# Attention with the side work of TensorE in smaller pieces and a fifth pair's bias added by matmul

**Profiler page.** How to read it: one execution, slowest core, us unless ns; L and a number is a source line. 1 busy time by engine, 2 the same in 40 slices (tenths; PEclk the granted TensorE clock), 3 DMA queues, 4 the chain that set the end, 5 groups by cost and what they waited for, 6 DMA issues and landing times.

```text
span 1753.9 us, 29893 instructions
## 1 busy us (share of the span) xinstructions
PE 1432.8 (82%) x8692; PEld 803.0 (46%) x8692; DVE 1240.2 (71%) x1932; ACT 1133.0 (65%) x1632; POOL 712.4 (41%) x954
## 2 busy tenths in 40 slices
PE   4577739999999999999999999996149999999632
PEld 2245513333333333333333333332049999999621
DVE  1244527787788787788788887886248888888587
ACT  2344318887787787787787787875048887888500
POOL 3122100014343352452543533435736777777700
PEclk8788778998998898898998998988569999999855
DMA  9654375222225222352322322222476666666399
GB/s 211 238 184 173 132 157 71 65 70 48 56 70 106 60 66 59 71 105 51 86 55 49 85 51 60 70 45 54 142 154 184 190 189 185 192 189 190 104 317 269
DMA packets 156867, 212.83 MB, mean 121 GB/s; under 512 B 39684, under 2 KB 132324, under 8 KB 156612
## 3 DMA queue, kind: packets, MB, share of 16 engines
q1 hardware_dynamic: 134040, 166.29, 36.9%
q0 software_dynamic: 14656, 32.39, 6.1%
q10 hardware_dynamic: 8064, 12.85, 2.2%
HBM read 139.46 MB, written 73.29 MB: 121 GB/s over the span
## 4 chain that ended last, share of the span: by engine, by line
PE 49%; issue 19%; DVE 10%; ACT 7%; DMA 7%; POOL 6%; SPq 2%; POOLq 0%; DVEq 0%; ACTq 0%
PE ps L1369 12%; PE ps L1352 10%; DVE sbias L1051 8%; PE ps L1453 8%; PE ps L1463 8%; ACT prob L831 7%; DMA yt<-y_dram 3%; PE ps L1382 3%; PE ps L1357 2%; POOL rows L725 2%; PE ps L1358 2%; POOL y_dram L742 1%; PE ps L1398 1%; PE ps L1442 1%; DMA strip<-pos_of 1%
## 5 line engine op out<-in xcount | busy, mean ns | idle before, releaser
L1051 DVE TENSOR_TENSOR sbias<-ps,bias 112x896 f32<-112x896 f32 x672 | 703.8, 1084 | 204.2 <-PE ps L1352 174.8
L831 ACT ACTIVATE prob<-sbias 112x896 f32<-112x896 f32 x672 | 631.0, 949 | 220.7 <-DVE sbias L1051 186.4
L1369 PE MATMUL ps<-prob,vst 112*32 112x448 f32 x3136 | 405.5, 591 | 5.5 <-ACT ob L818 4.1
L1352 PE MATMUL ps<-qst,kst 49*112 49x448 f32 x1568 | 315.2, 451 | 91.9 <-DVE sbias L1051 45.2
L1352 PEld LDWEIGHTS ps<-qst,kst 49*112 49x112 f32 x1568 | 130.0, 181 | 418.8 <-DVE sbias L1051 188.2
L742 POOL DMA_INDIRECT y_dram<-yv,xb x219 | 265.0, 1210 | 112.2 <-issue 74.1
L725 POOL DMA_INDIRECT rows<-rw,idx x224 | 211.8, 946 | 82.5 <-issue 70.7
L660 POOL TENSOR_TENSOR ob<-ob,bc 128x448 f32<-128x448 f32 x56 | 62.8, 1142 | 376.7 <-DMA bc<-r_dram 376.7
L1453 PE MATMUL ps<-x_r,w1c 128*128 128x384 f32 x584 | 168.4, 349 | 0.5 <-DMA w1c<-w_dram 0.5
L1463 PE MATMUL ps<-h_r,w2c 128*128 128x384 f32 x584 | 168.0, 348 | 0.5 <-ACT yc L898 0.5
L1212 DVE TENSOR_TENSOR h_l<-hs,h_r 128x768 fp32r<-128x768 f32 x146 | 140.6, 963 | 15.6 <-DVE h_r L1210 0.5
(11 more groups left out here) (188 smaller groups left out, 1654.2 us busy)
## 6 DMA issues: line engine op xcount, KB each, us to landing
w1c<-w_dram SPq DMA_DIRECT2D x73, 512.0 KB
qst<-q_parts SPq DMA_DIRECT2D x168, 112.0 KB
xb<-rows SPq DMA_DIRECT2D x73, 193.5 KB, 3.3
q_parts<-qp SPq DMA_DIRECT2D x56, 224.0 KB, 2.0
bc<-r_dram SPq DMA_DIRECT2D x56, 224.0 KB
yt<-y_dram SPq DMA_DIRECT2D x28, 448.0 KB, 8.2
xt<-in_x ACTq DMA_DIRECT2D x28, 224.0 KB, 3.8
xr<-in_x SPq DMA_DIRECT2D x28, 224.0 KB, 3.3
```

What stands on the lines that cost most here:

```text
L831: nc.scalar.activation(prob[:, q % PSLOTS, 2 * hp:2 * hp + 2, :], src, ACT.Exp).then_inc(exp_done, 1)
L1051: nc.vector.tensor_tensor(sbias[:, slot], ps[0:KC, BANKS[slot]:BANKS[slot] + 2, 0:QT], bias_rows(qt, r).unsqueeze(1).broadcast_to([KC, 2, ...
L1352: mm = nc.tensor.matmul(ps[0:KC, BANKS[slot] + e, 0:QT], kst[b % 2][rows_e, pair, r * KC:(r + 1) * KC], qst[rows_e, n % 2, pair, :], start ...
L1369: mm = nc.tensor.matmul(ps[j * VW:(j + 1) * VW, 4, 0:QT], vst[b % 2][:, r, GRP * g + j, :], prob[:, q % PSLOTS, j, :], start=(r == 0), sto ...
```

**Old kernel.**

| what | value |
|---|---|
| median of 3 runs | 1763.75 us (1762.63 to 1769.31) |
| profiled execution, its own time | 1755.7 us |
| its span in the profile | 1753.9 us |
| PE, DVE, ACT, POOL busy | 82%, 71%, 65%, 41% of the span |
| mean granted TensorE clock | 0.877 of full |
| DVE's bias addition | 672 times, mean 1084 ns |
| exponential, source in SBUF / in PSUM | 672 and 112 times, mean 949 / 905 ns |
| the router's logits | 16 matmuls in a row, every second tile |
| places of the rows | 833.05 to 833.82 us in the middle of the trace, every second tile |
| last loads before attention | 240 to 260 us, no engine busy |

**Computes.**

```python
x = x + conv(ln_c(x))                      # attention over 56x56 tokens, 4 images, C = 128
# conv: q = x Wq; k, v from a 2x2 stride-2 convolution, layernorm, Wkv (784 keys)
attn = einsum("bhnd,bhmd->bhnm", q, k) * hd ** -0.5      # 8 heads of 16
attn = softmax(attn + bias)                # bias = pos_emb[REL], the same for every head
out = einsum("bhnm,bhmd->bhnd", attn, v) @ proj_w + proj_b
t = tokens(x); t = t + ffn(ln_t(t))
# ffn: probs = softmax(xt @ Wr + br); top 2 of 8 experts, weights normalised
#      h = gelu(xn_e @ W1 + b1); y = h @ W2 + b2; sum of the two experts by weight
```

**Modification.** The projection (two heads' groups), the transposes, the logits and the places are issued in two pieces, each in a round of its own. The pairs on PE become 4, 9, 14, 20 and 25. Steps of ACT, DVE and POOL that belong to this side work move accordingly; the reads of places and logits move to the next tile. Before attention the two parts of the bias work on DVE (its low part and its largest value) are spread over the four rounds of keys, and the store of the spare rows moves from before attention into tile 2.

```diff
--- before.py
+++ after.py
@@ -122,6 +122,7 @@
         k_max = sb(ctx, "k_max", [C, 2 * B], F32)
         m2 = sb(ctx, "m2", [C, 4], F32)
         b_max = sb(ctx, "b_max", [KC, 1], F32)
+        b_part = sb(ctx, "b_part", [KC, 2], F32)
         s1 = sb(ctx, "s1", [1, 8], F32)
         eps_x = sb(ctx, "eps_x", [C, 1], F32)
         eps_k = sb(ctx, "eps_k", [C, 1], F32)
@@ -180,7 +181,7 @@
         bias_r = sb(parts, "bias_r", [KC, BROWS, FEAT], F32R)
         bias_l = sb(parts, "bias_l", [KC, BROWS, FEAT], F32R)
         SLOTS, PSLOTS = 3, 3
-        PE_PAIRS = (4, 11, 18, 25)
+        PE_PAIRS = (4, 9, 14, 20, 25)
         LAG = 2
         mid = ExitStack()
         kst = [sb(mid, f"kst{s}", [128, HPT, NK], F32R) for s in range(2)]
@@ -417,7 +418,7 @@
             for u in range(2):
                 sp.wait_ge(k_out[u], 32 * B)
             sp.wait_ge(shift_out, 32)
-            sp.wait_ge(parts_ready, 2)
+            sp.wait_ge(parts_ready, 3)
             for s in range(2):
                 for e in range(2):
                     row = HALF * e + SROW
@@ -469,12 +470,13 @@
             load_k(0, 0, kv_in[0])
             sp.wait_ge(v_out, 16 * B)
             sp.dma_start(vst[0][:].rearrange("p c h w -> p (c h w)"), v_dram[0]).then_inc(kv_in[0], 16)
-            sp.wait_ge(pool_step, 3)
-            fill(rows[E * REGION:E * REGION + SPARE * BLK, :], SUBS * E, SUBS * SPARE, dummy_out)
             for n in range(NT + 2):
                 if n + 1 < NT:
                     need(sp, qk_done, PPT * n)
                     load_q((n + 1) % 2, n + 1, q_in[(n + 1) % 2])
+                if n == 2:
+                    sp.wait_ge(pool_step, 3)
+                    fill(rows[E * REGION:E * REGION + SPARE * BLK, :], SUBS * E, SUBS * SPARE, dummy_out)
                 if n % NQ == 1 and n < NT - NQ:
                     load_batch(n // NQ + 1)
                 m = n - 1
@@ -726,14 +728,14 @@
                                 rows, bass.IndirectOffsetOnAxis(ap=idx[:, u * SUB + a, k:k + 1], axis=0),
                                 rw[:, u, a, k, :], None).then_inc(row_out, 16)
 
-            for n in range(NT + 3):
+            for n in range(NT + 4):
                 if routed(n) is not None:
                     scale_logits(routed(n))
+                if routed(n - 1) is not None:
+                    find_rows(routed(n - 1))
+                    scatter_rows(routed(n - 1))
                 if 1 <= n <= NT:
                     scale(n - 1)
-                if routed(n) is not None:
-                    find_rows(routed(n))
-                    scatter_rows(routed(n))
 
             def scatter(k, slot):
                 pool.wait_ge(yv_done, k + 1)
@@ -842,7 +844,7 @@
                     take_o(n - 1, 1)
                 if p == 15 and n < NT:
                     take_o(n, 0)
-                if p == 22 and 2 <= n < NT + 2:
+                if p == 18 and 2 <= n < NT + 2:
                     copy_tokens(n - 2)
                 i = routed(n)
                 if i is not None:
@@ -973,6 +975,7 @@
             nc.vector.tensor_tensor(wr_c[:], wr_sb[:], ps[:, 7, E * HC:E * HC + E], ALU.subtract).then_inc(wrc_done, 1)
             dve.wait_ge(xkv_done, NT + U)
             b_steps = Steps(dve, bound_ready)
+            LCUT, MCUT = BROWS * 2 // 3, BROWS // 3
             for b in range(B):
                 for u in range(2):
                     dve.wait_ge(mean_done, NT + 2 * b + u + 1)
@@ -985,9 +988,12 @@
                     nc.vector.tensor_copy(bias_r[:], bias[:]).then_inc(parts_ready, 1)
                 if b == 1:
                     dve.wait_ge(parts_ready, 1)
-                    nc.vector.tensor_tensor(bias_l[:], bias[:], bias_r[:].bitcast(F32), ALU.subtract).then_inc(parts_ready, 1)
+                    nc.vector.tensor_tensor(bias_l[:, 0:LCUT], bias[:, 0:LCUT], bias_r[:, 0:LCUT].bitcast(F32), ALU.subtract).then_inc(parts_ready, 1)
                 if b == 2:
-                    b_steps.did(nc.vector.tensor_reduce(b_max[:], bias[:].rearrange("p a b -> p (a b)"), AX.X, ALU.max, apply_absolute_value=True))
+                    nc.vector.tensor_tensor(bias_l[:, LCUT:BROWS], bias[:, LCUT:BROWS], bias_r[:, LCUT:BROWS].bitcast(F32), ALU.subtract).then_inc(parts_ready, 1)
+                    nc.vector.tensor_reduce(b_part[:, 0:1], bias[:, 0:MCUT].rearrange("p a b -> p (a b)"), AX.X, ALU.max, apply_absolute_value=True)
+                if b == 3:
+                    b_steps.did(nc.vector.tensor_reduce(b_part[:, 1:2], bias[:, MCUT:BROWS].rearrange("p a b -> p (a b)"), AX.X, ALU.max, apply_absolute_value=True))
                 for u in range(2):
                     dve.wait_ge(kxn_done, 2 * b + u + 1)
                     dve.wait_ge(v_done, 2 * b)
@@ -1002,6 +1008,8 @@
 
 
             dve.wait_ge(q_out, NT + 2 * B)
+            b_steps.wait()
+            nc.vector.tensor_reduce(b_max[:], b_part[:], AX.X, ALU.max)
             nc.vector.tensor_reduce(m2[:, 0:1], q_max[:], AX.X, ALU.max)
             b_steps.did(nc.vector.tensor_reduce(m2[:, 1:2], k_max[:], AX.X, ALU.max))
             b_steps.wait()
@@ -1081,7 +1089,7 @@
             def beside(n, p):
 
                 m = n - 1
-                if p == 18 and 0 <= m < NT:
+                if p == 20 and 0 <= m < NT:
                     dve.wait_ge(sum_in, 16 * NG * GRP * (m + 1))
                     nc.vector.reciprocal(sums[:, m % V], sums[:, m % V]).then_inc(r_done, 1)
                 m = n - 2
@@ -1104,14 +1112,20 @@
                     for a in range(SUB):
                         mm = nc.vector.bn_aggr(mv[:, m % V * SUB + a], stats[:, m % V * SUB + a])
                     mm.then_inc(mv_done, 1)
-                if n % 2 == 1 and n >= 3:
-                    i = (n - 3) // 2
-                    if p == 27 and n <= NT + 1:
+                if n % 2 == 0 and n >= 4:
+                    i = (n - 4) // 2
+                    if p == 1 and n <= NT + 2:
                         dve.wait_ge(lgm_done, i + 1)
                         nc.vector.tensor_copy(RAW, ps[0:TT, 5, 0:VS * E].rearrange("p (a e) -> p a e", e=E)).then_inc(lg_done, 1)
                 i = routed(n - 1)
                 if i is not None:
                     g0, g1 = (gates[:, i * VS:(i + 1) * VS, k:k + 1].rearrange("p a b -> p (a b)") for k in range(TOPK))
+                    if p == 1:
+                        dve.wait_ge(pos_done, i + 1)
+                        need(dve, idx_done, TOPK * i)
+                        step(nc.vector.tensor_tensor(POS, ps[0:TT, 5, 0:VS * E].rearrange("p (a e) -> p a e", e=E), per_expert(tail[0:TT]), ALU.add))
+                        steps.wait()
+                        nc.vector.tensor_tensor(tail[:], ps[:, 5, VS * E:VS * E + E], tail[:], ALU.add).then_inc(pos_read, 1)
                     if p == 6:
                         dve.wait_ge(ratio_done, i + 1)
                         step(nc.vector.tensor_scalar(DEN, RATIO, 1.0, None, ALU.add))
@@ -1138,13 +1152,6 @@
                     nc.vector.tensor_tensor(oh_b[:], OH1, OH2, ALU.add).then_inc(oh_done, 1)
                 if p == 21:
                     nc.vector.tensor_tensor(GAP_T, M2, M1, ALU.subtract).then_inc(gap_done, 1)
-                if p == 26:
-                    dve.wait_ge(pos_done, i + 1)
-                    need(dve, idx_done, TOPK * i)
-                    step(nc.vector.tensor_tensor(POS, ps[0:TT, 5, 0:VS * E].rearrange("p (a e) -> p a e", e=E), per_expert(tail[0:TT]), ALU.add))
-                if p == 27:
-                    steps.wait()
-                    nc.vector.tensor_tensor(tail[:], ps[:, 5, VS * E:VS * E + E], tail[:], ALU.add).then_inc(pos_read, 1)
 
             for n in range(NT + 4):
                 for p in range(PPT):
@@ -1370,33 +1377,37 @@
                                           prob[:, q % PSLOTS, j, :], start=(r == 0), stop=(r == NC - 1))
                 mm.then_inc(pv_done, 1)
 
-            def project(m):
-
-                pe.wait_ge(on_done, NG * (m + 1))
-                need(pe, copied, m)
-                if m % 2 == 0:
-                    need(pe, lg_done, m // 2)
-                else:
-                    need(pe, pos_read, m // 2)
-                for g in range(NG):
-                    mm = nc.tensor.matmul(ps[:, 5, 0:QT], pw_sb[:, g], ob[:, m % V, g], start=(g == 0), stop=(g == NG - 1))
-                mm.then_inc(proj_done, 1)
-
-            def turn_tokens(m):
-
-                pe.wait_ge(x2_done, m + 1)
+            def project(m, g):
+
+                if g == 0:
+                    pe.wait_ge(on_done, NG * (m + 1))
+                    need(pe, copied, m)
+                    if m % 2 == 0:
+                        need(pe, lg_done, m // 2)
+                    else:
+                        need(pe, pos_read, m // 2)
+                mm = nc.tensor.matmul(ps[:, 5, 0:QT], pw_sb[:, g], ob[:, m % V, g], start=(g == 0), stop=(g == NG - 1))
+                if g == NG - 1:
+                    mm.then_inc(proj_done, 1)
+
```

(54 more changed lines are left out.)

**Forecast.** The prediction took PE to set attention's pace; the pair paid for by less idle time, a steadier clock saving 41 us and evened bias work 1 or 2 us gave 1763.75 - 42 = about 1722 us, range 1702 to 1762.

**Outcome.** Run time went up by 2.2%.

| | before | changed |
|---|---|---|
| median | 1763.19 us (1755.91 to 1769.31, 4 runs) | 1805.8 us (1790.64 to 1830.46, 4 runs) |
| ratio | | 1.0215, 95% interval 1.0111 to 1.0318 |
| profiled execution / its span | 1755.7 / 1753.9 us | 1830.46 / 1828.7 us |
| mean granted clock | 0.877 | 0.857 |

The kernel became about 2% slower. The changed kernel's profiled execution is the longest of its four, with more of the 1.2 GHz clock than the others (0.857 against 0.867 to 0.887), so lengths of single tiles are read from stretches that ran wholly at full clock. The two shortest executions had a mean clock of 0.884 and 0.887, more than the 0.877 of the profiled execution before, and still took 1796.24 and 1790.64 us.

A forecast was written before the change was run, and what follows sets the result against it.

The forecast's parts named there:

- What bounds attention: 28 tiles of attention: PE sets the pace, busy 93.22 of 100 us in 700 to 800 us, DVE 81.26.
- The pair's own price: Attention: bias matmuls of a fifth pair on PE take 0.99 us a tile at full clock, 28 us over 28 tiles.
- The failed step: Attention tiles: smaller lumps and one DVE addition fewer cut PE's idle time by about 1.2 us, just paying for the pair.
- The second failed step: Attention tiles with logits: two lumps of 0.87 us, no clock drop after; a logits tile becomes 33.0 us.
- The split of the side work and the rest: Attention: mean tile 32.65 against 34.1 us, 41 us less; evened bias work before it saves 1 or 2 us.
- The evened bias work: Before attention: spreading the bias work on DVE over the rounds of keys saves 1 or 2 us.
- moving the spare rows' store: Before attention: the store is behind the loads that attention waits for, so moving it saves little.
- Two smaller figures: Attention before the change: places' lump about 1.1 us; slow clock 2.5 us of the 3.17 us between the two kinds of tile.
- The named way to the other side: Attention: clock still drops, waits on DVE stay, fifth pair adds 28 us: 1790 us; slower by over 0.5% had chance 0.13.

**Why the prediction was wrong.**

**The main cause.** The kernel slowed because five pairs instead of four have their bias added on PE. With four pairs and all else of the change kept, the kernel took 1745.87 us, 0.9834 of before; the full change is 1.0215 of before, so the pair costs about 3.9%, some 67 us. Put alone into the kernel before, the pair cost 3.5% (1838.52 us). It outweighs the rest of the change, which is worth 1.7%. The edit also moved two of the other pairs, and whether the number of pairs or their places matters more was not tested.

**What bounds attention: right.** PE sets the pace. At full clock a tile with logits has PE busy 31.57 of 34.40 us, DVE 26.47.

**The pair's own price: right.** 0.99 us a tile was forecast for its matmuls; PE's busy time is 1.05 us (tile with logits) and 1.24 us (places) more than with four pairs.

**The failed step: smaller lumps and "one addition fewer" on DVE let PE's idle time fall by about 1.2 us a tile, which pays for the pair.** It did not fall. In tiles at full clock PE idles 2.83 us (logits) and 3.10 us (places), against 2.64 and 3.35 us before. With four pairs it was 2.40 and 2.30 us: the rest of the change took off 0.6 us on average, half of what was forecast, and the fifth pair put it back.

The prediction took the waits that end with a bias addition for a DVE short of time. Most of them come from the order of the slots: pair 27, the last of a tile, and pair 0 of the next share slot 0, so PE's first scores of every tile wait for the addition just started, 0.90 to 1.19 us, with four pairs on PE as with five. PE's score matmuls over 300 to 1140 us in the kernel before, then in the changed kernel with four pairs:

```profile
L1352 PE MATMUL ps<-qst,kst 49*112 49x448 f32 x1386 | 277.0, 448 | 60.4 <-DVE sbias L1051 39.8 <-ACT prob L831 19.5
...
L1359 PE MATMUL ps<-qst,kst 49*112 49x448 f32 x1400 | 275.3, 440 | 42.9 <-DVE sbias L1059 26.4 <-ACT prob L833 10.5
```

With five pairs the waits for DVE are 25.2 us, so the addition that DVE was spared shortened them by next to nothing. With the slots used in turn across tiles they fell from 25.2 to 3.0 us, though DVE was busier, and the time from 1805.8 to 1735.84 us.

The fifth pair also brought a wait of its own. The code hands back a slot whose pair was on PE only after ACT's exponential, not after an addition. Pair 17 uses the slot of pair 14, which is on PE only when five pairs are, and PE now waits there for ACT, 0.58 us (logits) and 0.82 us (places) in full-clock tiles. That is about as much as the idle time that the pair added (0.43 and 0.80 us); over the 840 us PE's score matmuls waited 22.6 us for exponentials with five pairs and 10.5 us with four.

So the full-clock tile grew by 2.04 us (places) and 1.48 us (logits) for the pair: on average 1.76 x 28 = 49 us of the 67.

**The second failed step: logits in two lumps "should no longer be followed by a drop" of the clock.** From that the prediction took its whole gain. In the profiled execution, the longest of four, the clock was at 1.2 GHz for about 168 of 840 us, against 118 us before. In the two shortest its mean was 0.884 and 0.887, a little above the 0.877 before, and they still took 1796.24 and 1790.64 us: the clock did not bring the forecast gain, and the kernel was slower even where its mean clock was not.

The changed kernel's slow stretches come at the start of tiles, about 2 us behind that same wait of 0.90 to 1.19 us: the clock is 0.73 over 684 to 688 us, with the tile's first scores at 683.59 after 1.18 us of idle time. A tile with one such stretch takes 37.55 us against 34.01. With the slots in turn, and so without the wait, five pairs and the split lumps keep the clock at 0.99. In the kernel before with the slots in turn, where the logits are in one lump, the clock still fell right behind a lump and with no idle time (0.53 over 707 to 725 us).

Both a short wait and a lump of small matmuls are thus seen ahead of a fall. The trace before had both, in this order: the lump of logits, 1.18 us of idle time, and the fall, and the lump was given all of the blame. It also had a wait of 1.32 us at the start of the other tiles, with no fall behind it:

```profile
700.08 0.66 PE L1352 MATMUL ps<-qst,kst 49*112 49x448 f32 x4 [1.32 <-DVE sbias L1051]
...
728.52 1.74 PE L1398 MATMUL ps<-wr_c,x 128*112 128x8 f32 x16
...
732.92 1.09 PE L1352 MATMUL ps<-qst,kst 49*112 49x448 f32 x4 [1.18 <-DVE sbias L1051]
```

So neither the wait nor the lump is always followed by a fall, and what decides it was not found. With the fifth pair alone in the kernel before, the clock was 0.86 over the 840 us, with falls also behind the new wait for ACT, which is 0.94 to 1.18 us there. That this wait brings the additional falls is likely but was not tested by itself.

The Trainium skill, page "TensorE: Matmul & The Clock Gate", section "A second HAM failure mode: psum-queue depth-cycling", describes a kernel that cycles through PSUM banks and whose clock swings because PE idles briefly between groups of matmuls. The runs here agree in part: the clock went from 0.90 to 0.99 when the waits of about 1.1 us at a slot's reuse were taken out, but a wait of 1.32 us of the same kind came before no fall. The same page, section "Terms", puts the penalty at the slow time times the missing share of the clock, here half. By that page the places tile of 37.55 us, slow for 2 x 0.14 x 37.55 = 10.5 us, would lose an estimated 5.3 us. It measured 37.55 - 34.01 = 3.54 us, and the measurement decides: PE's busy time grew by 4.26 us, and its idle time shrank by 0.72 us.

**The split of the side work and the rest: right in sign, smaller in size.** The prediction gave the clock 41 us of gain. With four pairs the rest of the change brought 1.7%, about 29 us. A places tile at full clock went from 32.54 to 31.97 us, a logits tile from 32.82 to 32.92 us, some 7 us in all. Most of the remainder goes with the clock, whose mean over whole executions was 0.884 to 0.897, against 0.859 to 0.868 in the kernel before, run beside them; what is left for the part ahead of attention was not isolated. The evened bias work shortened the rounds of keys from 46.7 to 44.1 us, a little over the forecast 1 to 2 us; moving the spare rows' store did nothing for the load ahead of it (11.62 us against 11.02). Two smaller figures were off: the places' matmuls, put at about 1.1 us, take 0.77 us (833.05 to 833.82), and a places tile with a slow stretch took 35.46 us against 32.54 us without, so a stretch cost 2.92 us where the prediction had 2.5.

**The named way to the other side came nearest.** "The fifth pair is paid in full because the waits on DVE stay", with a clock that still drops, was priced at 1790 us; any slowing by over 0.5% was given a chance of 0.13. It came at 1805.8 us, worse by the new wait for ACT. The evidence was in the trace: of the four waits of PE inside the tile from 700.08 to 732.92 us only one, of 0.22 us, ended with an addition, and the others (0.30, 0.30 and 0.49 us) ended with ACT. The long waits that ended with an addition, 1.32 and 1.18 us, stood at this tile's start and at the next one's.

**What to carry to other kernels.**

Before work is moved off an engine to shorten the waits it ends, look at where those waits sit: a wait at the same place of every tile, behind the reuse of one buffer, is a matter of the ring's order (28 pairs on three slots do not come out even), and a lighter engine does not shorten it. Using the slots in turn across tiles gave 4% in the kernel before (1706.45 us); moving one more pair's bias onto the engine that sets the pace cost 3.5%. Ask also what will hand the buffer back afterwards: here a pair moved to PE traded a wait for an addition for a longer one for an exponential.

Two gains need not add up. Split side work and four pairs brought 1.7% with the old order of the slots, but with the slots in turn the kernel with split side work took 1726.6 us and the one without 1706.45 us. The projection, issued a round earlier, had come to wait 27.2 us for POOL over 840 us.

**What the runs showed of the hardware.**

With the fifth pair alone in the kernel before, the granted clock was 0.86 over 840 us in which PE was busy 779.98 us; it fell to 1.2 GHz again and again. A fall was preceded by an idle 1.18 us at a tile's start in the changed kernel and by 1.74 us of eight-column matmuls without any idle time in the kernel before with the slots in turn. In the feed-forward part, with PE busy 100 of 100 us (1400 to 1500), the clock stayed at 1.00. Taking a wait of 0.90 to 1.19 us a tile, about 29 us in all, out of the changed kernel made it 70 us faster, as the clock over 840 us rose from 0.90 to 0.99 with it.

The slow stretches also repeat with the rhythm of the tiles: in the changed kernel's profiled execution tiles of 37.5, 37.7, 40.6 and 34.4 us follow one another again and again, and the kernel's own runs spread by 40 us (1790.64 to 1830.46) where the kernel with the slots in turn and few slow stretches spreads by 4.4 us.
